# A recommendation tower: low parts taken from whole tables, paddings moved off VectorE, narrower one-hots in the last group, high parts first

## The chip, the cores and the metric

The kernel runs on one core of a Trainium2 chip. The metric is device time in microseconds (us) of one execution. The engines are TensorE (PE), VectorE (DVE), ScalarE (ACT), GpSimd (POOL) and SyncE (SP); each runs its own program in order and waits on semaphores.

## The reference

```python
e = stack([tbl_f[ids[:, f]] for f in range(26)], axis=1)     # 512 x 26 x 128 fp32
v = concatenate([dense[:, None, :], e], axis=1)              # 27 vectors a row
dots = einsum('bnd,bmd->bnm', v, v)[:, rows, cols]           # the 351 pairs n < m
h = concatenate([dense, dots, dense], axis=1)                # 512 x 607
h = relu(h @ W_top1 + b_top1)                                # 512
h = relu(h @ W_top2 + b_top2)                                # 256
y = h @ W_top3                                               # 512 x 1
```

Eleven of the looked-up tables have 1000 or 1250 rows, the other fifteen 1000 to 125000.

## The kernel before

**Two ways of looking up.** Fifteen fields are gathered from HBM by GpSimd (60 indirect DMAs of 128 rows: 4 tiles of 128 samples, 15 fields, in units of 4, 4, 4 and 3 fields). TensorE transposes each unit (`transpose_unit(s)`, s = 4 x tile + unit) and ScalarE or VectorE copies it into `xT` (`take_unit`). The gathers from tile 2 on wait for the transposes of two tiles before.

Eleven small tables ("hot") are loaded whole, in six groups of 1, 2, 2, 2, 2 and 2 tables, and looked up by matmul with a one-hot matrix. A table lies on 125 partitions in chunks of 128 columns: 10 chunks in group 0 and in the last group, 8 in the others. For exactness each table is split: ScalarE rounds it to a high part (`round_hi`, `round_first`), VectorE subtracts that and rounds the rest to a low part (`take_lo`), both in halves of a table. VectorE builds a one-hot of a chunk by comparing the ids, spread over the partitions, with the row number (`build`, L534): 512 columns in group 0, 2 x 512 in groups 1 to 4, and in the last group 2 x 256, since that group goes in two halves of the batch. The one-hots stand in a ring of 7 slots. TensorE multiplies high and low part of each chunk with its one-hot (`look_up_first` L331, `look_up` L346, `look_up_half` L365). A group begins only when all its low parts are there (L354).

**The ids** of the 11 tables are spread over the partitions by TensorE (`spread_ids`) in seven PSUM banks that other work uses later, and ScalarE moves them to `ids_b` (`move_ids`). TensorE's first `transpose_unit` waits for all 11 moves, and group 1 for the first 7.

**After the lookups,** for each tile of 128 samples: TensorE forms the dot products (`dot_products`), VectorE and ScalarE copy them to `gram` (`take_main`, `take_over`; VectorE the first two quarters, ScalarE the last two), and TensorE runs the three layers, with `relu1`, `relu2` and `take_y` between. `xT` has 32 columns a sample, of which two are padding, and `gram` 32 rows a quarter, of which two are padding; both paddings must be zero.

**Queues and order.** The order of every engine is written out by hand. SP's queue issues the first ids, two pieces of group 0's table (`load_first`), the other ids, the tables of group 1, the dense input, the tables of groups 2 to 5, and behind a wait for the low parts of group 2 the weights (into memory of tables that are done with). ScalarE's queue issues the small-table ids and the other two pieces of group 0. Then ScalarE moves ids, rounds, and moves groups and units: `round_hi(p + 2)`, `move_group(p)`, after group 0 the last three id moves and the dense input, then the units of that group. VectorE builds and takes low parts in turn, with the zeroing of `xT`'s padding (L616) after group 1, that of `gram` (L623) and the sum of W1's two dense parts (L626) in the last group.

Of the kernel before, what the change touches and what calls it, by code (L numbers as in the profile page):

```python
# [4 lines left out]
P = 128  # L5
SLOTS = 30
# [8 lines left out]
QUAD = 32  # L15
# [37 lines left out]
def dlrm_tower(nc, dense, ids, hot_ids, tables, w1, w1_pairs, b1, w2, b2, w3, y_out):  # L53
    fp32 = mybir.dt.float32
# [22 lines left out]
    NT = TABLES_TO[-1]  # L77
    RING = 7
    SLOT_AT = [0]
    BUILT_TO = []  # L80
# [4 lines left out]
    LAST = NG - 1  # L85
    PIECES = [(0, 2), (2, 5), (5, 8), (8, 10)]
    assert PC[0] == PIECES[-1][1]
# [18 lines left out]
    with ctx:  # L106
# [163 lines left out]
        def hi_done(j, half):  # L270
            return 2 * j + half + 1 + (len(PIECES) - 2) if j > 0 else (2, 4)[half]

        block = ctx.enter_context(nc.Block())

        @block.sync
        def _(sp):
            sp.dma_start(idx[:, 0, :], ids[:, 0, :]).then_inc(idx_first, 16)
            load_first(sp, 1)
            load_first(sp, 3)
            sp.dma_start(idx[:, 1:, :], ids[:, 1:, :]).then_inc(idx_rest, 16)  # L280
            load_tables(sp, 1)
            sp.dma_start(dense_s[:, :, :], dense[:, :, :]).then_inc(dense_in, 16)
            for p in range(2, NG):
                load_tables(sp, p)
            sp.wait_ge(lo_ready, 2 * TABLES_TO[2])
            sp.dma_start(w1d[:, 0, :], w1[0:D, :]).then_inc(w1_in, 16)
            sp.dma_start(w1d[:, 1, :], w1[D + PAIRS:D + PAIRS + D, :]).then_inc(w1_in, 16)
            sp.dma_start(w1p[:, :, :], w1_pairs).then_inc(w1_in, 16)
            with nc.allow_non_contiguous_dma(reason="biases and the last layer, once, under 2 KB each"):
                sp.dma_start(b1s[:, :], b1.rearrange("(c p) -> p c", p=P)).then_inc(bias_in, 16)  # L290
                sp.dma_start(b2s[:, :], b2.rearrange("(c p) -> p c", p=P)).then_inc(bias_in, 16)
                sp.dma_start(w2s[:, :, :], w2.rearrange("(c p) n -> p c n", p=P)).then_inc(w2_in, 16)
                sp.dma_start(w3s[:, :], w3.rearrange("(c p) o -> p (c o)", p=P)).then_inc(w2_in, 16)
            sp.wait_ge(y_copied, TILES)
            sp.dma_start(y_out.rearrange("b o -> o b"), y_row[:, :]).then_inc(y_stored, 16)
            sp.wait_ge(y_stored, 16)
# [24 lines left out]
        def _(pe):  # L321
# [8 lines left out]

            def look_up_first(part, half):  # L331
                n = PC[0]
                for c in range(half * n // 2, half * n // 2 + n // 2):
                    if part is hi:
                        pe.wait_ge(one_hot_ready, c + 1)
                        pe.wait_ge(hi_ready, [i for i, (a, e) in enumerate(PIECES) if a <= c][-1] + 1)
                    elif c == half * n // 2:
                        pe.wait_ge(lo_ready, half + 1)
                    last = nc.tensor.matmul(ps_big[:, 0, :], part_of(part, 0, 0, c), one_hot[:, c // 2, c % 2, :],
                                            start=(part is hi and c == 0), stop=(part is lo and c == n - 1))  # L340
                    if part is lo and c % 2 == 1 and c < n - 1:
                        last.then_inc(one_hot_used, 1)
                if part is lo and half == 1:
                    last.then_inc(group_sums, 1)

            def look_up(p):  # L346
                wait(pe, group_moved, p - 1)
                if p == 1:
                    pe.wait_ge(ids_moved, AT_ONCE)
                for c in range(PC[p]):  # L350
                    pe.wait_ge(one_hot_ready, BUILT_TO[p - 1] + c + 1)
                    if c == 0:
                        pe.wait_ge(hi_ready, hi_done(TABLES_TO[p] - 1, 1))
                        pe.wait_ge(lo_ready, 2 * TABLES_TO[p])  # L354
                    hot = one_hot[:, (SLOT_AT[p] + c) % RING]
                    for i in range(len(HOT_GROUPS[p])):
                        for part in (hi, lo):
                            last = nc.tensor.matmul(ps_big[:, 2 * (p % 2) + i, :], part_of(part, p, i, c),  # L358
                                                    hot[:, i, :], start=(c == 0 and part is hi),
                                                    stop=(c == PC[p] - 1 and part is lo))  # L360
                    if c < PC[p] - 1:
                        last.then_inc(one_hot_used, 1)
                last.then_inc(group_sums, 1)

            def look_up_half(half):  # L365
                if half == 0:
                    pe.wait_ge(group_moved, LAST - 1)
                    pe.wait_ge(hi_ready, hi_done(NT - 1, 1))
                    pe.wait_ge(lo_ready, 2 * NT)
                n = PC[LAST]  # L370
# [115 lines left out]
            spread_ids(0, 5)  # L486
            look_up_first(hi, 0)
            look_up_first(lo, 0)
            spread_ids(5, 8)
            look_up_first(hi, 1)  # L490
            spread_ids(8, NT)
            look_up_first(lo, 1)
            pe.wait_ge(ident_ready, 1)
# [37 lines left out]
        def _(dve):  # L531
            copy = nc.vector.tensor_copy

            def build(p, c):  # L534
# [3 lines left out]
                if p == 0:  # L538
                    dst, src = one_hot[:, c // 2, c % 2, :], ids_b[:, 0, :]
                else:  # L540
# [8 lines left out]
                    two = len(HOT_GROUPS[p])  # L549
                    dst, src = one_hot[:, n % RING, 0:two], ids_b[:, TABLES_TO[p] - two:TABLES_TO[p]]  # L550
                    if p == LAST:
                        at = bass.ts(c // PC[p], HALF)
                        dst, src = half_slot(c)[:, 0:two], src[:, :, at]
                nc.vector.tensor_scalar(dst, src, row, None, ALU.is_equal).then_inc(one_hot_ready, 1)  # L554

            def take_lo(p, i, half):
                j = TABLES_TO[p] - len(HOT_GROUPS[p]) + i
                n = PC[p] // 2
                cs = slice(half * n, half * n + n)
                dve.wait_ge(hi_ready, hi_done(j, half))  # L560
                if p == 2 and i == half == 0:
                    dve.wait_ge(group_sums, 1)
                nc.vector.tensor_tensor(part_all(lo, p, i)[:, cs], raw[p][:, i, cs],  # L563
                                        part_all(hi, p, i)[:, cs].bitcast(fp32), ALU.subtract).then_inc(lo_ready, 1)

# [42 lines left out]
            for c in range(PC[0]):  # L608
                if c in (4, 8):
                    take_lo(0, 0, c // 8)  # L610
                build(0, c)
            for c in range(PC[1]):
                if c < 4:
                    take_lo(1, c // 2, c % 2)
                build(1, c)
            nc.vector.memset(xT[:, :, SLOTS:], 0.0).then_inc(xT_padded, 1)  # L616
            for p in range(2, NG):
                build(p, 0)
                for c in range(1, 2 * PC[p] if p == LAST else PC[p]):
                    if c <= 2 * len(HOT_GROUPS[p]):  # L620
                        take_lo(p, (c - 1) // 2, (c - 1) % 2)
                    if p == LAST and c == PC[p] - 2:
                        nc.vector.memset(gram[:], 0.0).then_inc(gram_zeroed, 1)  # L623
                    if p == LAST and c == PC[p]:
                        dve.wait_ge(w1_in, 48)
                        nc.vector.tensor_tensor(w1d[:, 0, :], w1d[:, 0, :], w1d[:, 1, :], ALU.add  # L626
                                                ).then_inc(w1d_added, 1)
                    build(p, c)

            dve.wait_ge(bias_in, 32)  # L630
            dve.wait_ge(gram_zeroed, 1)
            take_main(0, 0, LEFT)
# [3 lines left out]
            take_over(0, 0)  # L636
            take_over(0, 1)
            take_main(1, 0, LEFT)
            take_main(1, 0, RIGHT)
# [41 lines left out]
        def _(act):  # L681
# [71 lines left out]
            act.dma_start(ids_int[:, :], hot_ids).then_inc(ids_in, 16)  # L753
            load_first(act, 0)
            load_first(act, 2)
            move_ids(0, 1)
            round_first(0)
            round_first(1)
            move_ids(1, 3)
            round_first(2)  # L760
            round_first(3)
            move_ids(3, 5)
            round_hi(1)
            move_ids(5, 8)
            for p in range(NG):
                if p + 2 < NG:
# [8 lines left out]
            act.wait_ge(bias_in, 32)  # L775
            act.wait_ge(gram_zeroed, 1)
            take_main(0, 2, LEFT)
# [24 lines left out]
            take_over(2, 2)  # L802
            relu1(1, 3)
            take_over(2, 3)
            take_unit(12)
            take_unit(14)
# [55 lines left out]
```

## Time and profile before

| | us |
|---|---|
| median of 3 runs | 111.87 (111.84 to 112.25) |
| the profiled execution | 111.85 |
| its span, first to last instruction | 109.9 |
| TensorE busy | 103.5 |
| VectorE, ScalarE busy | 77.3, 58.0 |
| GpSimd busy | 65.5 |
| mean granted clock of TensorE | 0.984 of full |

Busy times are sums over the span; an instruction's line names the helper that issues it. Starts are in us from the span's start. In a timeline instructions of one kind that follow one another are merged, with their count behind x, and the idle time before the first of them stands in brackets with what ended it.

### The profile page before, as it was taken

How to read it: one execution, taken by the hardware profiler on the slowest of the kernel's cores; microseconds unless marked ns; L12 is line 12 of the kernel's file. 1: busy time of each engine (PE TensorE's matmuls, PEld its weight loads, DVE VectorE, ACT ScalarE, POOL GpSimd, SP SyncE). 2: the span in 40 equal slices, each digit the busy share in tenths (PEclk: the TensorE clock that was granted, in tenths of full speed). 3: DMA queues.
4: the chain of work that ended last, by engine and by line, in shares of the span. 5: the costliest groups of instructions: out<-in, count | busy, mean ns of one | idle time of the engine just before them, and what ended most of it. 6: DMA issues, size and time to landing. Idle time of an engine off the chain costs nothing.

```text
span 109.9 us, 2648 instructions
## 1 busy us (share of the span) xinstructions
PE 103.5 (94%) x1063; PEld 91.6 (83%) x1063; DVE 77.3 (70%) x179; ACT 58.0 (53%) x138; POOL 65.5 (60%) x68
## 2 busy tenths in 40 slices
PE   6879999949999999999999999999999899999992
PEld 6537888828888888899999999999989798999970
DVE  4299999999999999999916903965089421893121
ACT  0894747999429539152416853844065621663110
POOL 3787777877777777887877777777777100000000
PEclk9995899999999999999999999999999999999999
DMA  2999999999999982111112122222122100000000
GB/s 42 242 248 232 253 259 276 270 246 258 258 227 332 331 231 64 40 51 42 33 46 54 49 54 48 63 57 52 49 54 66 30 6 0 6 0 0 0 0 1
DMA packets 6576, 12.55 MB, mean 114 GB/s; under 512 B 2819, under 2 KB 3831, under 8 KB 6437
## 3 DMA queue, kind: packets, MB, share of 16 engines
q1 hardware_dynamic: 4314, 8.12, 29.1%
q0 software_dynamic: 1920, 3.94, 13.8%
q10 hardware_dynamic: 330, 0.34, 0.9%
q8 instruction: 8, 0.13, 0.5%
q14 instruction: 4, 0.02, 0.1%
HBM read 12.39 MB, written 0.00 MB: 113 GB/s over the span
## 4 chain that ended last, share of the span: by engine, by line
PE 73%; DVE 18%; ACT 4%; ACTq 2%; issue 1%; DVEq 0%
PE ps_big L358 20%; PE ps_big L427 14%; PE ps_m L451 13%; DVE one_hot L554 11%; PE ps_m L464 6%; DVE lo L563 6%; PE ps_t L405 5%; PE ps_m L378 5%; PE ps_big L378 4%; PE ps_m L449 4%; ACTq L268 1%; ACT L723 1%; PE ps_t L476 1%; PE ps_m L476 1%; ACT table_mem L253 1%
## 5 line engine op out<-in xcount | busy, mean ns | idle before, releaser
L315 POOL DMA_INDIRECT vecs<-in_tbl,idx x60 | 64.7, 1078 | 19.2 <-issue 18.0
L554 DVE TENSOR_SCALAR one_hot<-ids_b,row_no 125x1024 fp32r<-125x1024 int16 (+1 forms) x62 | 35.7, 621 | 2.1 <-ACT ids_b L723 2.1
L358 PE MATMUL ps_big<-one_hot,hi 125*128 125x512 f32 x64 | 25.3, 395 | 1.5 <-DVE lo L563 1.5
L358 PE MATMUL ps_big<-one_hot,lo 125*128 125x512 f32 x64 | 25.0, 390 | 0.0
L246 DVE COPY table_mem<-ps_big 30x128 f32<-30x128 f32 x32 | 9.0, 282 | 12.0 <-PE ps_big L427 11.4
L692 ACT CAST hi<-table_mem 125x512 fp32r<-125x512 f32 (+1 forms) x20 | 11.5, 642 | 11.1 <-PE ps_big L358 6.5
L451 PE MATMUL ps_m<-table_mem 128*128 128x128 f32 x128 | 16.9, 275 | 0.0
L427 PEld LDWEIGHTS ps_big<-xT 128*64 128x64 f32 x512 | 15.3, 138 | 0.7 <-issue 0.3
L427 PE MATMUL ps_big<-xT 128*64 128x54 f32 x512 | 15.8, 220 | 0.0
L563 DVE TENSOR_TENSOR lo<-table_mem,hi 125x512 fp32r<-125x512 f32 (+1 forms) x22 | 15.6, 710 | 0.0
L451 PEld LDWEIGHTS ps_m<-table_mem 128*128 128x128 f32 x128 | 15.6, 192 | 0.0
L358 PEld LDWEIGHTS ps_big<-one_hot,hi 125*128 125x128 f32 x64 | 12.0, 188 | 4.2 <-issue 1.7
L246 ACT COPY table_mem<-ps_big 30x128 f32<-30x128 f32 x32 | 8.2, 258 | 13.6 <-PE ps_big L427 13.2
L358 PEld LDWEIGHTS ps_big<-one_hot,lo 125*128 125x128 f32 x64 | 12.0, 188 | 2.4
L253 DVE COPY table_mem<-ps_big 20x128 f32<-20x128 f32 (+3 forms) x32 | 9.0, 283 | 0.6
L405 PE MATMUL ps_t<-ident,vecs 128*128 128x128 f32 x60 | 8.2, 273 | 0.5 <-ACT xT L236 0.5
L253 ACT COPY table_mem<-ps_big 20x128 f32<-20x128 f32 (+3 forms) x32 | 8.2, 258 | 0.5
L464 PE MATMUL ps_m<-table_mem 128*128 128x128 f32 x64 | 8.3, 278 | 0.0
L405 PEld LDWEIGHTS ps_t<-ident,vecs 128*128 128x128 f32 x60 | 6.9, 140 | 1.3 <-issue 0.9
L464 PEld LDWEIGHTS ps_m<-table_mem 128*128 128x128 f32 x64 | 7.6, 192 | 0.3 <-issue 0.2
L236 ACT COPY xT<-ps_t 128x512 f32<-128x512 f32 (+1 forms) x12 | 6.7, 590 | 1.3 <-PE ps_t L405 1.3
L747 ACT ACTIVATE table_mem<-ps_m,b1s 128x128 f32<-128x128 f32 x8 | 2.9, 367 | 8.3 <-PE ps_m L451 8.3
(62 smaller groups left out, 112.1 us busy)
## 6 DMA issues: line engine op xcount, KB each, us to landing
table_mem<-in_tbl SPq DMA_DIRECT2D x8, 448.0 KB
table_mem<-in_tbl SPq DMA_DIRECT2D x2, 560.0 KB
table_mem<-in_w_pairs SPq DMA_DIRECT2D x1, 1024.0 KB, 15.2
vecs<-in_tbl,idx POOLq DMA_INDIRECT x60, 2.9
table_mem<-in_W_top SPq DMA_DIRECT2D x2, 256.0 KB, 11.1
table_mem<-in_W_top SPq DMA_DIRECT2D x1, 512.0 KB, 13.9
table_mem<-in_tbl SPq DMA_DIRECT2D x8, 52.0 KB
dense_s<-in_dense SPq DMA_DIRECT2D x1, 256.0 KB, 7.9
```

Of the source, the lines that this page charges most:

```text
L246: last = copy(gram[QUAD * g:QUAD * g + SLOTS, t % 2, :, bass.ts(j, QUAD)], gram_columns(j, SUFFIX_COLUMNS[g], SLOTS))
L253: last = copy(gram[QUAD * g:QUAD * g + rows, t % 2, :, bass.ts(j, QUAD)], gram_columns(j, PREFIX_COLUMNS[g], rows))
L315: nc.gpsimd.indirect_dma_start(vecs[:, t % 2, COLD.index(f), :], None, tables[f], bass.IndirectOffsetOnAxis(ap=idx[:, t, f:f + 1].bitcast( ...
L358: last = nc.tensor.matmul(ps_big[:, 2 * (p % 2) + i, :], part_of(part, p, i, c), hot[:, i, :], start=(c == 0 and part is hi), stop=(c == P ...
L378: last = nc.tensor.matmul(out, part_of(part, LAST, i, c), hot[:, i, :], start=(c == 0 and part is hi), stop=(c == n - 1 and part is lo))
L405: last = nc.tensor.matmul(ps_t[s % 2][:, i, :], vecs[:, t % 2, COLD.index(f), :], ident[:], start=True, stop=True, is_transpose=True)
L427: last = nc.tensor.matmul(ps_big[64 * k:64 * k + 64, bank, at:at + 2 * COLS], xT[:, b:b + 2, :].rearrange("p s n -> p (s n)"), xT[:, b:b + ...
L451: last = nc.tensor.matmul(ps_h1(o), w1p[:, c, bass.ts(o, P)], gram[:, t % 2, c, :], start=False, stop=(c == CHUNKS - 1))
L464: last = nc.tensor.matmul(ps_h2(o), w2s[:, c, bass.ts(o, P)], h1[:, c, :], start=(c == 0), stop=(c == OC1 - 1))
L554: nc.vector.tensor_scalar(dst, src, row, None, ALU.is_equal).then_inc(one_hot_ready, 1)
L563: nc.vector.tensor_tensor(part_all(lo, p, i)[:, cs], raw[p][:, i, cs], part_all(hi, p, i)[:, cs].bitcast(fp32), ALU.subtract).then_inc(lo_ ...
L692: copy(part_all(hi, p, i)[:, cs], raw[p][:, i, cs]).then_inc(hi_ready, 1)
```

## The change

Low parts are taken by whole tables (one instruction each in place of two). The padding of `xT` is written by ScalarE, as a copy of zeros, after its eighth id move; `gram`'s padding rows by four DMAs on SP's queue, from rows of the pair weights that are zero, behind the weight loads and a wait for the low parts of group 3. A build of the last group is two instructions of 256 columns, one a table. The sum of W1's parts comes after tile 0's copies of dot products. Group 0's table comes in three pieces, the first two on SP's queue, the third on ScalarE's; TensorE runs its ten high parts, then six id spreads, then its ten low parts. In groups 1 to 4 TensorE runs the high parts of three chunks, waits for the low parts, runs those three, and then goes on by chunks. In ScalarE's third tile `take_unit(12)` comes before `take_over(2, 3)`.

```diff
-    PIECES = [(0, 2), (2, 5), (5, 8), (8, 10)]
+    PIECES = [(0, 2), (2, 5), (5, 10)]        # and AHEAD = 3
 sp:
+            load_first(sp, 0)
             load_first(sp, 1)
-            load_first(sp, 3)
...
-            sp.wait_ge(lo_ready, 2 * TABLES_TO[2])
+            sp.wait_ge(lo_ready, TABLES_TO[2])
...
+            sp.wait_ge(lo_ready, TABLES_TO[3])
+            for g in range(4):
+                rows = slice(QUAD * g + SLOTS, QUAD * g + QUAD)
+                sp.dma_start(gram[rows].rearrange("p r c b -> p r (c b)"), w1_pairs[rows, 0:2, :]
+                             ).then_inc(gram_zeroed, 16)
 pe, look_up(p):
-                for c in range(PC[p]):
+                for c in range(AHEAD):
                     pe.wait_ge(one_hot_ready, BUILT_TO[p - 1] + c + 1)
                     if c == 0:
                         pe.wait_ge(hi_ready, hi_done(TABLES_TO[p] - 1, 1))
-                        pe.wait_ge(lo_ready, 2 * TABLES_TO[p])
+                    for i in range(len(HOT_GROUPS[p])):
+                        nc.tensor.matmul(ps_big[:, 2 * (p % 2) + i, :], part_of(hi, p, i, c),
+                                         one_hot[:, (SLOT_AT[p] + c) % RING, i, :], start=(c == 0), stop=False)
+                pe.wait_ge(lo_ready, TABLES_TO[p])
+                for c in range(AHEAD):
+                    for i in range(len(HOT_GROUPS[p])):
+                        last = nc.tensor.matmul(..., part_of(lo, p, i, c), ..., start=False, stop=False)
+                    last.then_inc(one_hot_used, 1)
+                for c in range(AHEAD, PC[p]):
...
 pe, main:
-            look_up_first(hi, 0)
-            look_up_first(lo, 0)
-            spread_ids(5, 8)
-            look_up_first(hi, 1)
-            spread_ids(8, NT)
-            look_up_first(lo, 1)
+            look_up_first(hi)
+            spread_ids(5, NT)
+            look_up_first(lo)
 dve, build(p, c):
                     if p == LAST:
-                        at = bass.ts(c // PC[p], HALF)
-                        dst, src = half_slot(c)[:, 0:two], src[:, :, at]
+                        pieces = [(half_slot(c)[:, i], ids_b[:, first + i, bass.ts(c // PC[p], HALF)])
+                                  for i in range(two)]
...
+                for dst, src in pieces:
+                    last = nc.vector.tensor_scalar(dst, src, row, None, ALU.is_equal)
+                last.then_inc(one_hot_ready, 1)
 dve, main:
-                if c in (4, 8):
-                    take_lo(0, 0, c // 8)
                 build(0, c)
...
-            nc.vector.memset(xT[:, :, SLOTS:], 0.0).then_inc(xT_padded, 1)
...
+            take_lo(0, 0)
+            for p in range(1, NG):
+                for c in range(2 * PC[p] if p == LAST else PC[p]):
+                    if c in (1, 3)[:len(HOT_GROUPS[p])]:
+                        take_lo(p, c // 2)
                     build(p, c)
...
             take_over(0, 1)
+            dve.wait_ge(w1_in, 48)
+            nc.vector.tensor_tensor(w1d[:, 0, :], w1d[:, 0, :], w1d[:, 1, :], ALU.add).then_inc(w1d_added, 1)
 act, main:
-            load_first(act, 0)
             load_first(act, 2)
...
             move_ids(5, 8)
+            act.wait_ge(still_ready, 1)
+            copy(xT[:, :, SLOTS:], still[:, 0:QUAD - SLOTS].unsqueeze(1).to_broadcast([P, B, QUAD - SLOTS])
+                 ).then_inc(xT_padded, 1)
...
             relu1(1, 3)
+            take_unit(12)
             take_over(2, 3)
-            take_unit(12)
```

## Rows read from the trace of the kernel before

**Rows 1.** The page's first part: busy us, share of the span, instructions.
```profile
PE 103.5 (94%) x1063; PEld 91.6 (83%) x1063; DVE 77.3 (70%) x179; ACT 58.0 (53%) x138; POOL 65.5 (60%) x68
```

**Rows 2.** The chain that ended last, in order: start us, us, what.
```profile
24.60 7.54 PE ps_big L358 x32
...
85.31 0.26 ACT table_mem L253
...
86.41 0.60 ACT xT L236
87.14 0.95 PE ps_t L405 x7
```

**Rows 3.** Timeline of TensorE around unit 0 and group 2's start.
```profile
22.24 0.39 PE L358 MATMUL ps_big<-one_hot,lo 125*128 125x512 f32 x1
22.49 0.63 PE L405 MATMUL ps_t<-ident,vecs 128*128 128x128 f32 x4
24.60 0.47 PE L358 MATMUL ps_big<-one_hot,hi 125*128 125x512 f32 x1 [1.47 <-DVE lo L563]
```

**Rows 4.** Timeline of VectorE, groups 0 to 2 and the last group.
```profile
5.02 1.68 DVE L554 TENSOR_SCALAR one_hot<-ids_b,row_no 125x512 fp32r<-125x512 int16 x4 [2.05 <-ACT ids_b L723]
...
14.87 3.39 DVE L554 TENSOR_SCALAR one_hot<-ids_b,row_no 125x1024 fp32r<-125x1024 int16 x5
18.43 0.91 DVE L616 MEMSET xT<- 128x1024 f32 x1 [0.16 <-issue]
...
23.78 0.67 DVE L563 TENSOR_TENSOR lo<-table_mem,hi 125x512 fp32r<-125x512 f32 x1
...
46.78 0.81 DVE L563 TENSOR_TENSOR lo<-table_mem,hi 125x640 fp32r<-125x640 f32 x1
...
51.44 4.04 DVE L554 TENSOR_SCALAR one_hot<-ids_b,row_no 125x512 fp32r<-125x512 int16 x10
```

**Rows 5.** Timeline of ScalarE, from its first DMAs to the last id move.
```profile
1.38 1.62 ACTq L268 DMA_DIRECT2D table_mem<-in_tbl  x4
...
13.63 0.60 ACT L723 CAST ids_b<-ps_m 125x512 int16<-125x512 f32 x1
15.86 1.14 ACT L692 CAST hi<-table_mem 125x512 fp32r<-125x512 f32 x2 [1.63 <-DMA table_mem<-in_tbl]
17.81 1.14 ACT L692 CAST hi<-table_mem 125x512 fp32r<-125x512 f32 x2 [0.81 <-DMA table_mem<-in_tbl]
18.86 1.13 ACT L704 COPY xT<-ps_big 128x512 f32<-128x512 f32 x1
...
21.77 0.58 ACT L723 CAST ids_b<-ps_big 125x512 int16<-125x512 f32 x1
...
27.01 1.19 ACT L711 COPY xT<-ps_big 128x1024 f32<-128x1024 f32 x1
```

**Rows 6.** Timeline of GpSimd: seven of its 60 gathers.
```profile
17.40 1.02 POOL L315 DMA_INDIRECT vecs<-in_tbl,idx  x1 [0.30 <-issue]
18.72 1.97 POOL L315 DMA_INDIRECT vecs<-in_tbl,idx  x1 [0.30 <-issue]
...
43.53 1.49 POOL L315 DMA_INDIRECT vecs<-in_tbl,idx  x1 [0.31 <-issue]
...
46.85 1.65 POOL L315 DMA_INDIRECT vecs<-in_tbl,idx  x1 [0.30 <-issue]
...
53.13 2.47 POOL L315 DMA_INDIRECT vecs<-in_tbl,idx  x1 [0.30 <-issue]
55.91 0.95 POOL L315 DMA_INDIRECT vecs<-in_tbl,idx  x1 [0.31 <-issue]
...
84.64 0.94 POOL L315 DMA_INDIRECT vecs<-in_tbl,idx  x1 [0.30 <-issue]
```

**Rows 7.** The gathers' line L315 from 84 us on: the last two.
```profile
DMA to landing us min/median/max: 2.4/2.4/2.5
```

**Rows 8.** One stretch of group 0: busy of each engine, clock, DMA.
```profile
8.30:11.50 3.20, 3.20 (x9) 2.51 (x8) 3.20 (x7) 1.14 (x2) 2.59 (x3) 0.50 1.06 243
```

More of the change, by code:

```diff
@@ L78, in dlrm_tower @@
     RING = 7
+    AHEAD = 3
     SLOT_AT = [0]
@@ L270, in hi_done @@
         def hi_done(j, half):
-            return 2 * j + half + 1 + (len(PIECES) - 2) if j > 0 else (2, 4)[half]
+            return len(PIECES) + 2 * (j - 1) + half + 1
         block = ctx.enter_context(nc.Block())
@@ L329, in spread_ids, with look_up_first @@
                                      start=True, stop=True).then_inc(ids_spread, 1)
-            def look_up_first(part, half):
+            def look_up_first(part):
                 n = PC[0]
-                for c in range(half * n // 2, half * n // 2 + n // 2):
+                for c in range(n):
                     if part is hi:
@@ L336, in look_up_first @@
                         pe.wait_ge(hi_ready, [i for i, (a, e) in enumerate(PIECES) if a <= c][-1] + 1)
-                    elif c == half * n // 2:
-                        pe.wait_ge(lo_ready, half + 1)
+                    elif c == 0:
+                        pe.wait_ge(lo_ready, 1)
                     last = nc.tensor.matmul(ps_big[:, 0, :], part_of(part, 0, 0, c), one_hot[:, c // 2, c % 2, :],
@@ L342, in look_up_first @@
                         last.then_inc(one_hot_used, 1)
-                if part is lo and half == 1:
+                if part is lo:
                     last.then_inc(group_sums, 1)
@@ L353, in look_up @@
                         pe.wait_ge(hi_ready, hi_done(TABLES_TO[p] - 1, 1))
-                        pe.wait_ge(lo_ready, 2 * TABLES_TO[p])
-                    hot = one_hot[:, (SLOT_AT[p] + c) % RING]
+                    for i in range(len(HOT_GROUPS[p])):
[4 more added lines that the diff above has]
+                    for i in range(len(HOT_GROUPS[p])):
+                        last = nc.tensor.matmul(ps_big[:, 2 * (p % 2) + i, :], part_of(lo, p, i, c),
+                                                one_hot[:, (SLOT_AT[p] + c) % RING, i, :], start=False, stop=False)
+                    last.then_inc(one_hot_used, 1)
+                for c in range(AHEAD, PC[p]):
+                    pe.wait_ge(one_hot_ready, BUILT_TO[p - 1] + c + 1)
                     for i in range(len(HOT_GROUPS[p])):
@@ L358, in look_up @@
                             last = nc.tensor.matmul(ps_big[:, 2 * (p % 2) + i, :], part_of(part, p, i, c),
-                                                    hot[:, i, :], start=(c == 0 and part is hi),
+                                                    one_hot[:, (SLOT_AT[p] + c) % RING, i, :], start=False,
                                                     stop=(c == PC[p] - 1 and part is lo))
@@ L368, in look_up_half @@
                     pe.wait_ge(hi_ready, hi_done(NT - 1, 1))
-                    pe.wait_ge(lo_ready, 2 * NT)
+                    pe.wait_ge(lo_ready, NT)
                 n = PC[LAST]
@@ L538, in build @@
                 if p == 0:
-                    dst, src = one_hot[:, c // 2, c % 2, :], ids_b[:, 0, :]
+                    pieces = [(one_hot[:, c // 2, c % 2, :], ids_b[:, 0, :])]
                 else:
@@ L549, in build, with take_lo @@
                     two = len(HOT_GROUPS[p])
-                    dst, src = one_hot[:, n % RING, 0:two], ids_b[:, TABLES_TO[p] - two:TABLES_TO[p]]
+                    first = TABLES_TO[p] - two
                     if p == LAST:
-                        at = bass.ts(c // PC[p], HALF)
-                        dst, src = half_slot(c)[:, 0:two], src[:, :, at]
-                nc.vector.tensor_scalar(dst, src, row, None, ALU.is_equal).then_inc(one_hot_ready, 1)
-            def take_lo(p, i, half):
+                        pieces = [(half_slot(c)[:, i], ids_b[:, first + i, bass.ts(c // PC[p], HALF)])
+                                  for i in range(two)]
+                    else:
+                        pieces = [(one_hot[:, n % RING, 0:two], ids_b[:, first:first + two])]
+                for dst, src in pieces:
+                    last = nc.vector.tensor_scalar(dst, src, row, None, ALU.is_equal)
+                last.then_inc(one_hot_ready, 1)
+            def take_lo(p, i):
                 j = TABLES_TO[p] - len(HOT_GROUPS[p]) + i
[L558 to L561, printed above, removed]
+                dve.wait_ge(hi_ready, hi_done(j, 1) if p > 0 else len(PIECES))
+                if p == 2 and i == 0:
                     dve.wait_ge(group_sums, 1)
-                nc.vector.tensor_tensor(part_all(lo, p, i)[:, cs], raw[p][:, i, cs],
-                                        part_all(hi, p, i)[:, cs].bitcast(fp32), ALU.subtract).then_inc(lo_ready, 1)
+                nc.vector.tensor_tensor(part_all(lo, p, i), raw[p][:, i], part_all(hi, p, i).bitcast(fp32),
+                                        ALU.subtract).then_inc(lo_ready, 1)
             def take_unit(s):
@@ L608, in _ @@
             for c in range(PC[0]):
-                if c in (4, 8):
-                    take_lo(0, 0, c // 8)
                 build(0, c)
[L612 to L615, printed above, removed]
-            nc.vector.memset(xT[:, :, SLOTS:], 0.0).then_inc(xT_padded, 1)
[L617 to L627, printed above, removed]
+            take_lo(0, 0)
[3 more added lines that the diff above has]
+                        take_lo(p, c // 2)
                     build(p, c)
             dve.wait_ge(bias_in, 32)
-            dve.wait_ge(gram_zeroed, 1)
+            dve.wait_ge(gram_zeroed, 64)
             take_main(0, 0, LEFT)
@@ L758, in _ @@
             round_first(1)
-            move_ids(1, 3)
+            move_ids(1, 2)
             round_first(2)
-            round_first(3)
-            move_ids(3, 5)
+            move_ids(2, 5)
             round_hi(1)
             move_ids(5, 8)
+            act.wait_ge(still_ready, 1)
+            copy(xT[:, :, SLOTS:], still[:, 0:QUAD - SLOTS].unsqueeze(1).to_broadcast([P, B, QUAD - SLOTS])
+                 ).then_inc(xT_padded, 1)
             for p in range(NG):
@@ L775, in _ @@
             act.wait_ge(bias_in, 32)
-            act.wait_ge(gram_zeroed, 1)
+            act.wait_ge(gram_zeroed, 64)
             take_main(0, 2, LEFT)
```

## The prediction

> **What bounds the kernel now.** I read the page's busy shares first, then the chain that ended last in order of time, then the timelines of TensorE, VectorE, ScalarE and GpSimd. TensorE is busy for 94% of the span, GpSimd for 60% [rows 1]. In the chain TensorE takes over at 24.60 us and keeps it, but for one gap before 87.14 that ScalarE ends [rows 2] and under 1 us at the last layers. So from 24.60 on the time is fixed TensorE work, and a change pays in three places only: when that work starts, the gap near 87, and whatever can stop TensorE anew.
>
> The start: table group 1 ends with the matmul of 22.24, TensorE transposes gather unit 0 at 22.49, and then waits 1.47 us, until VectorE's last low part of group 2 (the 0.67 us from 23.78) is there [rows 3, 4]. VectorE has no idle time of note from 5 to 55 us; the row of 18.43 is a 0.91 us zeroing in the middle of it [rows 4].
>
> The gap: `take_unit(12)` starts on ScalarE at 86.41, behind the four copies of `take_over(2,3)` that start at 85.31; the seven transposes of units 14 and 15 follow at 87.14 [rows 2].
>
> The engine beside the path: GpSimd issues 60 gathers in a row and never waits for anybody; beside an idle VectorE one takes 0.94 us with 0.30 between, so one per 1.25 us. The last is issued at 84.64 and lands 2.4 us later, at 87.04 [rows 6, 7]. Unit 15 needs it. Four transposes of unit 14 go ahead at about 0.11 us apiece (chain, 0.95 for seven, overlapped), so unit 15 begins at 87.14 + 0.45 = 87.59 [rows 2]. The gathers have only 87.59 - 87.04 = 0.55 us of slack: any larger gain of TensorE has to be matched by GpSimd.
>
> **Start of the run.** ScalarE issues two table DMAs fewer (four take 1.62 us [rows 5]), so its first move of ids and VectorE's first one-hot come up to 0.8 us earlier, 4.3 in place of 5.02 [rows 4]. Then come ten builds without low parts between. A 512-column build follows the last at (4.04 - 0.48)/9 = 0.40 us, a 1024-column one at 0.66 (3.39 us for five) [rows 4]. So 4.3 + 10 x 0.40 = 8.3, and the whole low part. A low part of 512 columns lasts 0.67, one of 640 0.81: 1.1 ns a column, so 1.23 for 1024 and 1.5 for 1280, up to 0.1 less than two halves [rows 4]. SP issues as many DMAs in front of the tables as before (pieces 0 and 1 in place of 1 and 3). TensorE is handed its group-0 low parts at 9.8; with six id matmuls and ten low ones at 0.23 it is done at about 12.8, or 13.7 if the granted clock again stands at 0.50 between 8.3 and 11.5 [rows 8].
>
> Group 1 now waits for ids number 7 (the move of 13.63 is number 8; so 13.75 as before [rows 5]) and runs three chunks of high parts, 6 x 0.23 = 1.4 us, while VectorE finishes the low parts at about 14.2. 32 matmuls at 0.23 from 13.8 end at 21.1, in place of 22.5.
>
> **What is late next.** `transpose_unit(0)` waits for all 11 id moves. ScalarE makes the last at 21.77, done 22.3 [rows 5]. Its chain back: the table of 17.81, for which ScalarE waited 0.81 on a DMA, two roundings (1.05), two copies of group 0 (18.86 to 20.74), three id moves. The SP queue and its bytes ahead of that table are as before, so this stays. TensorE idles from 21.1 to 22.3, transposes for 0.45 and starts group 2 at about 22.85, with its three high chunks while the low parts are ready at 21.8 by VectorE's sum (group 1 built by 17.5, one build 0.66, low 1.2, two builds, low 1.2). **Gain 24.60 - 22.85 = 1.75 us.** Bounds: 0, if the id moves slip by as much (the old wait is then merely replaced), and 2.1, the whole way from 24.60 to the end of the transposes if DMA delivers earlier by 0.3.
>
> **Paddings.** The ScalarE copy of 128x1024 costs 1.0 to 1.2 us (1.19 for such a one from PSUM [rows 5]; the nearest row from below is VectorE's 0.91). It stands between the id move ending at 14.2 and the table of 15.86, for which ScalarE waited 1.63 us [rows 5]: hidden, 0.4 to 0.6 us are left. Without that cover it is 1.2 on the id moves and so on the start of group 2. VectorE loses 0.91 twice; TensorE does not see the second one. SP's four zeroing DMAs wait for the low parts of group 3 (about 30 us), behind the weight loads, and are needed only when the first dot products end (56): I value them at nothing, bounded by 0 and the 26 us between. Nothing follows them on SP but the output store.
>
> **VectorE's slack.** The new wait for low parts inside a group has that group's remaining chunks behind it on TensorE, and the first chunk's ring slot comes free after 8 matmuls in place of 4, 0.9 us later; VectorE's last build of a group waits for it (the eighth of group 2 from 24.4 to 24.7), and nobody for that build. With group 2 at 22.85, group 3's low parts come at 29.7 for a start at 31.3, the last group's at 45.8 for a start of 47.2. The 256-column piece isn't in the trace; by the two larger sizes (0.40 and 0.66) half of 512 is 0.26, bounds 0.20 and 0.40. A build becomes 0.53 us in place of 0.40 (bounds 0.40 and 0.79), the 20 cost +2.6 us (0 to +7.9), and the builds end at 54.8 (59.8 at worst). TensorE's first half takes 0.48 a chunk and starts five builds behind; VectorE's next work is at 56.3. Cost 0, at worst 0.6. The sum on `w1d` (0.7 us) goes to a stretch in which VectorE waited over 4 us for the next dot products: 0.
>
> **Near 87.** The relu before `take_over(2,3)` ends at 85.29, the transposes of unit 12 at 85.33; so unit 12's copy runs 85.35 to 85.95. Layer 2's first half ends on TensorE at 86.4 and is then what unit 14 follows: 87.14 - 86.43 = **0.7 us**. `take_over(2,3)`, 1.07 later at most, ends at 87.0; the dot products that need it come behind unit 15 (from 86.9), its transposes and half of layer 2. Bounds 0 and 0.7.
>
> **TensorE alone:** 1.75 + 0.7 = 2.45 us. It reaches unit 15 at 87.59 - 2.45 = 85.15, and the gathers must land by then, 1.9 us earlier than now.
>
> **GpSimd's sum.** A gather beside 1024-column builds took 1.02 (17.40); one that began 0.3 us into the 0.91 us zeroing took 1.97 (18.72); one that began in a 0.81 us low part ahead of four 512-column builds 1.65 (46.85); one under ten such builds 2.47 (53.13) [rows 4, 6]. From the 30th gather at 43.53 to the 37th at 55.91, beside the last group's builds, each cost 12.38/7 = 1.77 us, against 1.25 [rows 6]. Taking the zeroing away gives 1.97 - 1.02 = 0.95: the 30th starts at 42.6. Let r be the time per gather until VectorE stops building at 54.8; then the last is issued at 54.8 + (30 - 12.2/r) x 1.25 and lands 2.4 later. That is 83.1 for r = 1.32 (as beside 1024 columns), 86.05 for 1.77, 87.5 for 2.1, 89.2 for 2.78 (53.13 to 55.91, the worst pair). TensorE never sees it while r is below 1.6. I take r = 1.45: the long waits look like turns lost at the boundary of two builds, and shorter pieces give more boundaries.
>
> The Trainium skill, "SBUF — State Buffer", section "SBUF: two separate sides", says that VectorE in a two-port mode and GpSimd exclude one another for a whole instruction, and that a gather's descriptors can't be written meanwhile. By it a wait is at most one piece, 0.26, hence r no more than 1.51. The trace agrees that builds slow gathers, but not with one instruction as the limit: 2.47 - 0.94 = 1.53 is nearly four of the 0.40 us builds [rows 4, 6].
>
> **Forecast:** 109.9 - 2.45 = 107.45 of span, plus 1.95 outside it (the profiled execution took 111.85, its span 109.9; the median of the runs is 111.87): 109.4, and with 0.1 for TensorE waiting a little at unit 15, 109.5 us. Its own range is 109.0 to 109.9.
>
> **Rivals.**
> 1. *The gathers bind in part*: r stays at 1.77, or whole low parts of 1.2 us each hold back a gather that begins in them. The last lands at 86.05, the gain is 0.55 + 0.99 = 1.55: 110.3. For it: the row of 53.13. Against: 1024-column builds with low parts between never cost more than 1.02.
> 2. *They eat the gain*: the trend 1.32, 1.77 goes on to r = 2.1; landing 87.5, gain 0.1: 111.7.
> 3. *Slower*: 34 pieces of 0.26 us in a row (from 45.8 to 54.8) starve GpSimd as the ten of 51.44 did. r = 2.78, landing 89.2, unit 15 1.6 us later than now: 113.5. It makes the kernel slower by over 0.5% from r = 2.35. Against: the ten were one gather's ill luck; the gather before them took 1.2.
> 4. *The start is not gained*: the padding or a later table pushes the id moves, group 2 begins at 24.6 as before. Only the 0.7 near 87 is left: 111.2. Against: 0.4 us of cover and unchanged bytes.
>
> **Chances.** Forecast 0.46, rival 1 0.22, rival 2 0.10, rival 3 0.14, rival 4 0.08. What this kernel's measurement can tell from no change is 0.5%, 0.56 us: below 111.31 is faster, above 112.43 slower. Rival 4 lies on the border and goes half to each side: faster 0.46 + 0.22 + 0.04 = 0.72, same 0.10 + 0.04 = 0.14, slower 0.14. The range 109.0 to 112.0 leaves out rival 3 and a little below (a table 0.3 us earlier and a longer start).
>
> **What would show it.** Right: group 2's first matmul near 22.9 with no wait for low parts; the idle time before unit 0 ended by ScalarE's ids; no gather near 18.7 over 1.1 us; gathers between 42 and 55 at 1.3 to 1.6; unit 15 transposed near 85.2. Wrong: TensorE waiting before unit 15 for a gather landing after 87; group 2 at 24 or later; low parts late for the last group.

## The result and the profile after

The changed kernel takes 109.31 us (median of 4 runs, 108.85 to 109.67) against 111.88 before: ratio 0.976, 95% interval 0.973 to 0.978. The profiled execution took 109.31 us with a span of 107.5. A ratio leaves out runs more than 1.5% above the fastest of the same kernel; below these are five of six runs with wide pieces (no ratio is given there), four of six with the zeroings back as well, and two of six in the repeat.

TensorE around unit 0 and around units 14 and 15, in the kernel after (start, us, engine, line, instruction; in brackets the idle time before it and what ended it). The answers to [rows 3]:

```profile
20.90 0.39 PE L373 MATMUL ps_big<-one_hot,lo 125*128 125x512 f32 x1
22.57 0.63 PE L420 MATMUL ps_t<-ident,vecs 128*128 128x128 f32 x4 [1.28 <-ACT ids_b L725]
...
84.74 0.93 PE L420 MATMUL ps_t<-ident,vecs 128*128 128x128 f32 x7
```

The old wait of 1.47 us for a low part, before group 2, is gone. A new one of 1.28 us, for ScalarE's id moves, stands before unit 0. The chain of waits of the kernel after shows the start of group 2 (start, us, what); 24.60 in [rows 2] has become 23.21:

```profile
22.57 0.63 PE ps_t L420 x4
23.21 1.39 PE ps_big L361 x6
24.60 1.38 PE ps_big L366 x6
25.98 4.54 PE ps_big L373 x20
...
84.01 0.89 PE ps_m L479 x8
84.91 0.76 PE ps_t L420 x7
85.67 0.89 PE ps_m L479 x8
```

In the chain's own count the start moved by 24.60 - 23.21 = 1.39 us and units 14 and 15 by 87.14 - 84.91 = 2.23; the span shrank by 2.4. In the timeline group 2's first matmul moved from 24.60 to 22.96, 1.64 (the chain books a start behind the modelled end of the transposes). Of the rest 0.1 came in group 4 (7.40 us in the chain before, 7.28 now) and 0.7 at units 14 and 15, where no wait for ScalarE is left.

ScalarE, the answers to [rows 5]:

```profile
14.04 1.18 ACT L766 COPY xT<-still 128x1024 f32<-128x1024 f32 x1
15.08 1.15 ACT L694 CAST hi<-table_mem 125x512 fp32r<-125x512 f32 x2
17.88 1.14 ACT L694 CAST hi<-table_mem 125x512 fp32r<-125x512 f32 x2 [1.65 <-DMA table_mem<-in_tbl]
...
21.85 0.58 ACT L725 CAST ids_b<-ps_big 125x512 int16<-125x512 f32 x1
```

The padding (1.18) stands in what used to be a wait; the table of 17.88 is still what ScalarE waits for, and the last id move comes 0.08 us later than before. VectorE, the answers to [rows 4]:

```profile
4.49 4.19 DVE L569 TENSOR_SCALAR one_hot<-ids_b,row_no 125x512 fp32r<-125x512 int16 x10 [1.55 <-ACT ids_b L725]
...
20.93 1.21 DVE L577 TENSOR_TENSOR lo<-table_mem,hi 125x1024 fp32r<-125x1024 f32 x1
...
46.37 10.54 DVE L569 TENSOR_SCALAR one_hot<-ids_b,row_no 125x256 fp32r<-125x256 int16 x34
56.83 2.40 DVE L247 COPY table_mem<-ps_big 30x128 f32<-30x128 f32 x8
```

34 pieces take 10.54 us, 0.31 each, and the copies of tile 0 follow without a gap. GpSimd, the answers to [rows 6]:

```profile
9.10 1.80 POOL L321 DMA_INDIRECT vecs<-in_tbl,idx  x1 [0.30 <-issue]
...
18.22 1.02 POOL L321 DMA_INDIRECT vecs<-in_tbl,idx  x1 [0.31 <-issue]
...
43.52 1.09 POOL L321 DMA_INDIRECT vecs<-in_tbl,idx  x1 [0.30 <-issue]
...
47.56 0.95 POOL L321 DMA_INDIRECT vecs<-in_tbl,idx  x1 [0.30 <-issue]
...
56.31 0.94 POOL L321 DMA_INDIRECT vecs<-in_tbl,idx  x1 [0.30 <-issue]
...
81.28 0.94 POOL L321 DMA_INDIRECT vecs<-in_tbl,idx  x1 [0.30 <-issue]
```

The 30th gather starts at 43.52, as before (43.53), but the last one at 81.28 in place of 84.64, and it lands 2.5 us later, near 83.8. Unit 15 is begun at 84.74 + 0.45 = 85.2: the slack is 1.4 us, though TensorE is 2.4 us ahead.

### The profile page after: what moved, and what is told of

Read it like the earlier page. It is cut to its first block, busy times and chain, and to the rows that moved or that the text cites. A ratio compares the mean times of both kernels' runs of the same rounds, so it can differ in the third digit from the quotient of the medians.

```text
span 107.5 us, 2653 instructions
## 1 busy us (share of the span) xinstructions
PE 102.2 (95%) x1063; PEld 90.4 (84%) x1063; DVE 79.7 (74%) x186; ACT 59.1 (55%) x138; POOL 62.2 (58%) x68
## 4 chain that ended last, share of the span: by engine, by line
PE 77%; DMA 10%; SPq 5%; ACT 4%; issue 1%; DVE 0%
PE ps_big L442 14%; PE ps_m L466 13%; PE ps_big L373 13%; DMA table_mem<-in_tbl 10%; PE ps_m L479 7%; PE ps_t L420 6%; PE ps_m L393 5%; PE ps_big L393 4%; PE ps_m L464 4%; PE ps_big L361 4%; PE ps_big L366 4%; SPq L263 3%; SPq L269 1%; ACT hi L694 1%; PE ps_t L491 1%
## 5 line engine op out<-in xcount | busy, mean ns | idle before, releaser
L321 POOL DMA_INDIRECT vecs<-in_tbl,idx x60 | 61.3, 1022 | 19.2 <-issue 18.0
L569 DVE TENSOR_SCALAR one_hot<-ids_b,row_no 125x256 fp32r<-125x256 int16 (+2 forms) x82 | 39.5, 547 | 2.0 <-ACT ids_b L725 1.6
L373 PE MATMUL ps_big<-one_hot,lo 125*128 125x512 f32 x40 | 15.6, 389 | 0.0
L373 PE MATMUL ps_big<-one_hot,hi 125*128 125x512 f32 x40 | 15.6, 389 | 0.0
L577 DVE TENSOR_TENSOR lo<-table_mem,hi 125x1024 fp32r<-125x1024 f32 (+1 forms) x11 | 14.2, 1294 | 0.0
L373 PEld LDWEIGHTS ps_big<-one_hot,hi 125*128 125x128 f32 x40 | 7.5, 188 | 1.6
L373 PEld LDWEIGHTS ps_big<-one_hot,lo 125*128 125x128 f32 x40 | 7.5, 188 | 1.5
```

The lines of the kernel that those rows point to most:

```text
L321: nc.gpsimd.indirect_dma_start(vecs[:, t % 2, COLD.index(f), :], None, tables[f], bass.IndirectOffsetOnAxis(ap=idx[:, t, f:f + 1].bitcast( ...
L569: last = nc.vector.tensor_scalar(dst, src, row, None, ALU.is_equal)
L577: nc.vector.tensor_tensor(part_all(lo, p, i), raw[p][:, i], part_all(hi, p, i).bitcast(fp32), ALU.subtract).then_inc(lo_ready, 1)
```

## The experiments

All are edits of the changed kernel, except two of the kernel before. Times are medians; ratios are against the kernel before on the same chip.

**Narrow pieces undone.**

```diff
   # at, for short: the columns of this half of the batch
-  pieces = [(half_slot(c)[:, i], ids_b[:, first + i, at]) for i in range(two)]
+  pieces = [(half_slot(c)[:, 0:two], ids_b[:, first:first + two, at])]
```

> The changed kernel, but a build of the last group is again one instruction of 2 x 256 columns. Theory (the narrow pieces are what lets GpSimd keep its pace beside the last group): the gathers from about 43.5 to 53 us take some 1.77 us each as in the kernel before, the last lands near 86 in place of 83.8, unit 15 is transposed near 86.1 in place of 85.2, and the time is 109.3 + 0.9 = 110.2 us. Rival (the faster gathers come from elsewhere, from whole low parts or the missing zeroing): the gathers stay under 1.4 us each and the time is 109.3, or a little less, since VectorE is done 2 us earlier.

115.4 us (six runs, 112.9 to 117.9) where 110.2 was expected: even the shortest run is slower than the kernel before. The profile is of a run of 115.61. GpSimd beside the last group, TensorE at unit 15, and one stretch behind it (window, length, busy of the engines, granted clock, DMA):

```profile
42.54 2.25 POOL L321 DMA_INDIRECT vecs<-in_tbl,idx  x1 [0.30 <-issue]
45.10 1.89 POOL L321 DMA_INDIRECT vecs<-in_tbl,idx  x1 [0.30 <-issue]
47.29 1.28 POOL L321 DMA_INDIRECT vecs<-in_tbl,idx  x1 [0.30 <-PE ps_t L420]
48.88 1.28 POOL L321 DMA_INDIRECT vecs<-in_tbl,idx  x1 [0.30 <-issue]
50.46 2.47 POOL L321 DMA_INDIRECT vecs<-in_tbl,idx  x1 [0.30 <-issue]
53.23 0.94 POOL L321 DMA_INDIRECT vecs<-in_tbl,idx  x1 [0.30 <-issue]
...
86.14 0.94 POOL L321 DMA_INDIRECT vecs<-in_tbl,idx  x1 [0.30 <-issue]
```

```profile
88.71 0.90 PE L420 MATMUL ps_t<-ident,vecs 128*128 128x128 f32 x3 [2.88 <-DMA vecs<-in_tbl,idx]
89.40 1.91 PE L479 MATMUL ps_m<-table_mem 128*128 128x128 f32 x8
```

```profile
88.00:92.00 4.00, 3.29 (x25) 3.07 (x27) 0.82 (x2) 0.37 (x1) 0.00 (x0) 0.50 0.01 3
```

The direction is as the theory had it, the rate is worse: five gathers in 53.23 - 42.54 us, 2.14 each, where 1.77 was expected. The last issue, 86.14, is 4.9 us later than with narrow pieces, where I had expected some 2; 4.15 of it are lost in these five (the same five take 6.54 us with narrow pieces, 42.27 to 48.81). TensorE stands still for 2.88 us before unit 15. Then comes a cost that no theory had: in the stretch behind that wait the granted clock is 0.50, the 1.2 GHz level, eight matmuls of layer 2 span 1.91 us in place of 1.06, and tile 3's dot products take 5.46 us in the chain in place of 3.87. How much of this the five other runs have, no trace shows; the shortest is 2.7 us below the profiled one. The rival is out: without the narrow pieces the whole gain is lost.

**And both zeroings back on VectorE** (`memset` of `xT`'s padding after group 1, of `gram` in the last group, as in the kernel before; wide pieces).

> As the run with 2 x 256 builds, and both zeroings are VectorE's again, at their old places. Theory (GpSimd sets what TensorE can gain): the gather beside the zeroing near 18 us costs 1 us more, the last lands at about 87, as in the kernel before, TensorE waits for it before unit 15, and the time is 111.2 us, though group 2 still starts near 23. Rival (zeroings and builds cost GpSimd nothing that counts): 109.3 to 109.5.

Two of six runs, 111.76 and 111.99, give a ratio of 1.000 (0.998 to 1.002); the other four took 113.6 to 115.5. Expected were 111.2. The profile is of a run of 113.61; the two short ones have none. In it the gather beside the zeroing took 1.97 us again, and group 2's first matmul starts at 22.91, so TensorE's gain at the start is there. It is given back at one place, by a wait and by the clock behind it (third line, as above: 0.57 from 88 to 92 us):

```profile
84.80 0.60 PE L415 MATMUL ps_t<-ident,vecs 128*128 128x128 f32 x4
87.84 0.71 PE L415 MATMUL ps_t<-ident,vecs 128*128 128x128 f32 x3 [2.44 <-DMA vecs<-in_tbl,idx]
...
88.00:92.00 4.00, 4.00 (x53) 3.78 (x54) 0.82 (x2) 0.37 (x1) 0.00 (x0) 0.57 0.01 4
```

**Only the order of `take_unit(12)` undone.**

```diff
-  take_unit(12); take_over(2, 3)
+  take_over(2, 3); take_unit(12)
```

> The changed kernel with take_over(2,3) ahead of take_unit(12) again. Theory: TensorE waits for ScalarE's copy of unit 12 before unit 14, 0.7 us; the time is 110.0 us. Rival (that wait would be taken up by the gathers anyway): 109.3.

109.66 us, ratio 0.981 (0.978 to 0.984), with runs at 109.1 to 109.3 and at 110.0 to 110.3. The wait is back, 0.49 us on TensorE and more on its weight loads; the profiled run was one of the shorter ones, and there the table of 17.88 came at 17.18 and group 2 0.7 us earlier. So the wait is shown. Its price is 0.35 by the medians, less than the 0.7 expected, but the start moves from run to run: in the profiled run group 2 began 0.7 earlier than in the changed kernel's profile and the span is only 0.1 shorter, so some 0.6 was lost behind the start.

```profile
84.67 0.95 PE L420 MATMUL ps_t<-ident,vecs 128*128 128x128 f32 x7 [0.49 <-ACT xT L237]
```

**The id moves earlier.**

```diff
-  move_ids(5, 8)
+  move_ids(5, NT)       # and move_ids(8, NT) after group 0 goes
```

> The changed kernel, but ScalarE makes its last three id moves right behind the others, before the padding and before it rounds group 2. Theory (the 1.28 us that TensorE waits before unit 0 is the id moves alone): unit 0 is transposed at 21.2 in place of 22.6, group 2 starts near 21.6, and 1.2 to 1.3 us are gained: 108.0 us; the gathers then land within 0.2 us of their need. Rival (something else is late there: the high parts of group 2's second table, the first sums, or one-hots): group 2 starts at 22.5 or later and the time is 109.0 to 109.3.

108.66 us, ratio 0.972 (0.970 to 0.973), where 108.0 was expected: 0.6 below the changed kernel's medians (109.31, and 109.22 in the repeat below), but its runs, 108.5 to 109.0, lie inside the spread of that kernel's. Unit 0 comes at 21.17 and group 2 at 21.53, as expected, so the wait before unit 0 was the id moves. But only half of the 1.3 us arrives at the end, by the medians and by the span (107.0 against 107.5). The last group waits for its low parts, and VectorE's copies of tile 0 begin at 56.35, only 0.5 us earlier than in the changed kernel: VectorE is the bound now.

```profile
44.77 0.93 PE L420 MATMUL ps_t<-ident,vecs 128*128 128x128 f32 x7
46.22 0.36 PE L393 MATMUL ps_big<-one_hot,hi 125*128 125x256 f32 x1 [0.53 <-DVE lo L577]
```

**High parts ahead undone** (`wait_ge(lo_ready, TABLES_TO[p])` moved in front of group p's first matmul).

> The changed kernel, but groups 1 to 4 wait for all low parts before their first matmul, so the three chunks of high parts ahead hide nothing. Theory (they have no part in the gain, since the id moves let group 2 start only at 22.9, after its low parts at 22.1): group 1 ends 0.5 us later, inside the 1.28 us that TensorE waits anyway, group 2 starts as before, and the time is 109.3 us, within 0.3. Rival (the order high first is what removed the old wait of 1.47 us): group 2 waits for low parts and the time is over 110 us.

108.83 us, ratio 0.973 (0.969 to 0.977), no slower than the changed kernel. Group 1 now waits 0.93 us for low parts, and that vanishes in the wait before unit 0:

```profile
14.52 1.61 PE L362 MATMUL ps_big<-one_hot,hi 125*128 125x512 f32 x6 [0.93 <-DVE lo L578]
...
23.10 0.63 PE L421 MATMUL ps_t<-ident,vecs 128*128 128x128 f32 x4 [1.07 <-ACT ids_b L726]
```

**Early id moves, and high parts ahead in the last group's first half too** (three chunks, as `look_up` does).

> The run with early id moves, in which TensorE stood still for 0.5 us before the last group, for its low parts; here the last group's first half too runs the high parts of three chunks before it waits for low parts. Theory (those 0.5 us are the low parts alone): 0.4 to 0.5 us less than with early id moves, 108.2 us. Rival (VectorE bounds the last group anyway, by one-hots, or the gathers do): 108.5 to 108.7, no change.

108.69 us, ratio 0.972 (0.970 to 0.975): no gain over the early id moves. In its profile the wait for low parts is gone, but that run lost 0.6 us at the start before the dense input's transposes, and 0.2 us before tile 1's dot products, for VectorE's copies of tile 0. The second is the rival's point: VectorE, not this order, bounds that stretch (its copies of tile 0 end at 61.24, and tile 1's dot products start at 61.34). How much the 0.6 us is chance stays open.

**The kernel before, with narrow pieces alone.**

> The kernel before, with the last group's builds as two instructions of 256 columns each, and nothing else changed. Theory (narrow pieces only make room for the gathers, which had 0.55 us of slack and were not the bound): the last gather lands near 84 in place of 87.0, VectorE's builds end 3 to 4 us later, and the time stays at 111.9 us, within 0.3. Rival (the gathers were the bound already): 111.2 or less. Second rival (the longer builds bind TensorE): 112.5 or more.

112.46 us, ratio 1.005 (1.003 to 1.007): a little slower, and outside the 0.3 us around 111.9 that was expected. The last gather was issued at 81.72 in place of 84.64, and the time did not fall, so the first rival is out. The builds ended at 59.3, VectorE copied tile 0 until 64.0, and tile 1's dot products waited 0.34, which I had put at nothing. That is the second rival's direction; the profile, of the shortest run (112.14), shows 0.34 of the 0.57 us:

```profile
63.20 0.60 PE L405 MATMUL ps_t<-ident,vecs 128*128 128x128 f32 x4
64.14 1.05 PE L427 MATMUL ps_big<-xT 128*64 128x54 f32 x29 [0.34 <-issue]
```

**The kernel before, with `take_unit(12)` first alone.**

> The kernel before, with take_unit(12) ahead of take_over(2,3), and nothing else changed. Theory: of the 0.7 us that TensorE could gain, only what the gathers allow is gained, since the last lands at 87.04 and unit 15 was begun at 87.59: 0.5 us, 111.35 us, with a wait for the gather in front of unit 15. Rival (the gathers hold back nothing): 111.2 us and no such wait.

111.42 us, ratio 0.996 (0.994 to 0.997), and the gathers stop TensorE where 0.55 us of slack said they would:

```profile
86.54 0.60 PE L405 MATMUL ps_t<-ident,vecs 128*128 128x128 f32 x4
87.53 0.55 PE L405 MATMUL ps_t<-ident,vecs 128*128 128x128 f32 x3 [0.39 <-DMA vecs<-in_tbl,idx]
```

**Only the zeroings back on VectorE, pieces narrow.**

> The changed kernel with narrow pieces, but both zeroings are VectorE's again, at their old places. Theory: the 0.95 us that the gather beside the first zeroing loses stays inside the gathers' slack of 1.4 us; but VectorE's builds, which ended at 56.9, just when the first dot products were done, end about 1 us later, its copies of tile 0 do too, and the dot products of tile 1 wait for them some 0.6 us: 109.9 us. Rival (the paddings were only in the way of the gathers): 109.3, no wait before tile 1's dot products.

110.3 us, ratio 0.985 (0.984 to 0.986), 1 us above the changed kernel. The gather beside the first zeroing took 1.98 us (18.89), and TensorE did not wait for gathers. VectorE's copies of tile 0 began at 59.07, after dot products that ended at 58.3, and tile 1's waited 0.19; the one-hots of the last group also came slower than TensorE took them (its first half 5.18 us in the chain, 4.80 in the changed kernel). The profiled run, the longest of seven, had its table late, at 19.31, so it may show less of these waits than an earlier start would. Which of the two zeroings costs how much was not separated.

**Quarter pieces** of 128 columns. One run, 114.08 us.

> The changed kernel with the last group's builds in pieces of 128 columns, four to a build. Theory (a gather waits for the end of a piece, so shorter pieces cost it less): every gather beside these builds stays under 1.1 us, though VectorE's builds take some 0.8 us each and end past 60 us, which makes the kernel 2 to 4 us slower. Rival (only the ratio of a gather's time to a piece's pitch counts, and 0.26 happens to suit): gathers of 1.2 us and more come back.

```profile
43.26 1.48 DVE L579 TENSOR_TENSOR lo<-table_mem,hi 125x1280 fp32r<-125x1280 f32 x1
...
46.24 1.48 DVE L579 TENSOR_TENSOR lo<-table_mem,hi 125x1280 fp32r<-125x1280 f32 x1
47.64 14.15 DVE L571 TENSOR_SCALAR one_hot<-ids_b,row_no 125x128 fp32r<-125x128 int16 x68
```

```profile
44.26 1.30 POOL L321 DMA_INDIRECT vecs<-in_tbl,idx  x1 [0.31 <-issue]
...
47.11 1.43 POOL L321 DMA_INDIRECT vecs<-in_tbl,idx  x1 [0.30 <-issue]
...
50.09 0.94 POOL L321 DMA_INDIRECT vecs<-in_tbl,idx  x1 [0.30 <-issue]
```

Beside 68 pieces in a row a gather costs what it costs beside an idle VectorE, 0.94, so the rival is out. The only two longer ones, over the 1.1 us that the theory allowed, began inside a low part, and each ends 0.82 us after it (44.26 + 1.30 = 45.56 against 43.26 + 1.48 = 44.74; 48.54 against 47.72). VectorE pays: 0.21 us a piece, its builds end at 61.8, and TensorE waits for one-hots and 2.15 us for the copies of tile 0. The kernel is some 4.8 us slower than the changed one, more than the 2 to 4 expected.

**The changed kernel again.**

> The changed kernel once more, unchanged, on this chip, for the spread of its time. Theory (TensorE's start of group 2 follows the landing of the second table of group 2, which moves from run to run by up to 1 us): times between 108.5 and 109.9 us, and the span follows that landing. Rival (the spread is in the gathers): a wait before unit 15 in the longer runs.

109.22 us, ratio 0.973 (0.970 to 0.977). Four runs took 108.34 to 109.66, the other two 111.2 and 113.7 (expected: 108.5 to 109.9); one of the six is slower than the kernel before. Those two have no profile, so what lengthened them is open. The profiled run is the shortest, and its table came at 16.63:

```profile
16.63 1.14 ACT L694 CAST hi<-table_mem 125x512 fp32r<-125x512 f32 x2 [0.85 <-DMA table_mem<-in_tbl]
```

Over the profiles the rounding of that table, unit 0's transposes and the span go together: 16.63, 21.33, 106.5 here; 17.88, 22.57, 107.5 in the first profile; 18.39, 23.10, 108.0 with low parts first. The distance from the rounding to unit 0 is 4.7 us each time. So the theory holds in the profiles; of the repeat's other three shorter runs it is not shown. The kernel before does not show this spread: ten of its eleven runs beside these lie between 111.8 and 112.0. Its group 2 waits for VectorE, later than these landings: in three profiles of it and its two edits the table came at 17.81, 18.17 and 18.04, and group 2 began at 24.60, 24.59 and 24.63.

## Why the prediction was right

**The start** (1.75 us predicted): 1.64 by the timeline, with the wait that I had named as next: id moves, held by the table's DMA. The last id move was put at 22.3 to the end and stood at 22.43. Early id moves moved unit 0 by 1.4 us, which shows the cause. What took the old wait away is that VectorE's low parts of group 2 are ready at 22.1 in place of 24.5: it started 0.5 us earlier, has no zeroing in front of them, and has three builds of group 2 ahead of the last one in place of four. With that the order high first has no part in it; the run without high parts ahead is no slower. With the zeroing back (and wide pieces) the low parts came at 22.08 + 1.21 = 23.29, after group 2's first matmul at 22.91, and TensorE did not wait, since its high parts go first. So in these profiles either of the two is enough; no run undoes both. Whole low parts, the new order of group 0 and the later sum of W1's parts were not undone by themselves, so what each is worth is not shown.

**The gap at unit 14** (0.7 predicted): gone, and back when the order is undone. The kernel before could take only 0.47 of it, since the gathers then stop TensorE.

**The gathers**: the step that carried the risk, and the one with errors that cancelled. I had the 30th gather 0.95 us earlier; it was not. The zeroing's 0.95 was gained (1.97 to 1.02 near 18 us), and lost before that, under ten builds in a row and the first whole low parts: the sixth and seventh gathers' starts moved from 10.98 and 12.28 to 11.20 and 13.00; the last 0.2 went between the 13th and the 30th. In exchange r was smaller than my 1.45: 1.28 from 43.52 to 56.31, while the builds last, and 1.26 over all 30 gathers, hardly more than the 1.25 beside an idle VectorE. By the prediction's formula r = 1.45 makes the last one land at 84.2; it landed at 83.8. The trend that rival 2 drew from two sizes, 1.32 for 1024 columns and 1.77 for 512, does not go on: outside low parts 256 gives 1.25 (47.56 to 56.31 for seven gathers) and 128 the same. That shorter pieces would do was right, and in part luck, for the reason given, more boundaries, is not shown: by it 1024 columns, with the fewest, should cost the most, and they cost less than 512.

The Trainium skill's rule ("SBUF — State Buffer", section "SBUF: two separate sides") gave, by the prediction's estimate from it, r up to 1.51 for pieces of 0.26. The trace stays under it for 256 and 128 columns. For 512 it doesn't: one gather under such builds took 2.47 again, a wait of 1.53, so the limit of one instruction is not what is seen there. Both gathers of 2.47 ended 0.12 to 0.13 us after the last build of the row (50.46 + 2.47 = 52.93 against 45.99 + 6.81 = 52.80 with wide pieces; 55.60 against 55.48 [rows 4, 6]); others in such rows took 1.18 to 1.28. Why 512 columns are the bad size, and in which mode VectorE runs these builds, no run shows. The builds with wide pieces:

```profile
45.99 6.81 DVE L568 TENSOR_SCALAR one_hot<-ids_b,row_no 125x512 fp32r<-125x512 int16 x17
```

**VectorE's slack** was the mis-sized term. A piece was put at 0.26 and the end of the builds at 54.8; it was 0.31 and 56.9, when the dot products of tile 0 had just ended (56.6). I had named that stretch and left 1.5 us; nothing was left. It cost nothing in the changed kernel, but in the kernel before narrow pieces alone cost 0.5%, and with the zeroings back it was 1 us: with narrow pieces, moving them off VectorE pays here, in the last group, and not where I had looked, at the gathers.

**Rival 3's price** was too low. Starved gathers are not only waited for: TensorE's clock is down behind the wait. In the profiled run with wide pieces layer 2 lost 1.91 - 1.06 = 0.85 us by it and tile 3's dot products 5.46 - 3.87 = 1.59, so the wait alone would have made some 113 of its 115.6 us (an estimate from these rows).

## What to carry to other kernels

Beside the chain that ends last, work out the slack of every engine that runs free of it and meets it late; it tells how much of a gain can arrive, and a part that gains nothing by itself (narrow pieces alone: 0.5% slower) may be what lets the others arrive. A wait that disappears from an in-order engine is to be followed to the next one by date, here from low parts to id moves to a table's DMA. Price a long wait of TensorE with the clock behind it, not with its length alone.

## What the runs showed of the hardware that was not expected

- Beside VectorE's one-hot builds, low parts and zeroings among them, a gather came every 1.32 us at 1024 columns and every 1.28 at 256. At 512 it was 1.77 and 1.81 in two profiles of the kernel before and its edit, and 2.14 with wide pieces in the changed kernel: the middle size is the bad one. At 256 and 128 columns and outside low parts it was 1.25.
- VectorE pays for it in its turn: pieces of 256 columns follow each other at 0.31 us on average, above the 0.26 by the two larger sizes. In the kernel before with narrow pieces one piece in the time of each gather, 0.5 us after the gather's start, took 0.54 to 0.55 (at 56.03, 57.28 and 58.53, with gathers at 55.52, 56.77 and 58.01), the others 0.33 to 0.34:

```profile
58.26 0.34 DVE L556 TENSOR_SCALAR one_hot<-ids_b,row_no 125x256 fp32r<-125x256 int16 x1
58.53 0.55 DVE L554 TENSOR_SCALAR one_hot<-ids_b,row_no 125x256 fp32r<-125x256 int16 x1
```

- A gather that began inside a low part ended 0.82 us after that part, twice out of twice under quarter pieces. The four such gathers of the changed kernel (9.10, 11.20, 43.52 and 46.17) do the same, and over all thirteen profiles it is 0.81 to 0.92 us for each of the 55 gathers that began over 0.02 us after a low part's start and over 0.15 us before its end. Gathers that began within 0.02 us of its start were not held: 0.94 at 42.27 and 44.92 in the changed kernel.
- After TensorE had stood 2.88 us, the granted clock was 0.50 from 88 to 92 us, and after 2.44 us it was 0.57 in the same stretch. After 1.28 and 1.47 us of waiting (before unit 0 in the changed kernel, before group 2 in the kernel before) it stayed at 1.00.
